# Gated cross-attention with a binary feed-forward layer: transposes by DMA, double-bank maxima, and another layout of the feed-forward part

### Which function is being tuned?

```python
# x (16, 128, 256), ctx (16, 128, 64); 32 query heads, 8 key/value heads, head size 8
def xattn(q, k, v):                       # k = v = ctx
    scores = einsum('bkgsd,bktd->bkgst', qh, kh) / sqrt(8)
    return einsum('bkgst,bktd->bkgsd', softmax(scores), vh)
def ffn(x, up_w, down_w, up_s, down_s, out_s):      # up_w (1024, 256), down_w (256, 1024)
    hidden = relu(einsum('bsd,hd->bsh', x, sign(up_w)) * up_s)
    return einsum('bsh,dh->bsd', hidden, sign(down_w)) * down_s * out_s
x = x + tanh(g_xattn) * xattn(layernorm(x), ctx, ctx)
x = x + tanh(g_ffn) * ffn(layernorm(x), ...)
```

### What does the change do?

- The stacked queries of batches 2 to 15, the keys of batches 4 to 15, the signs of both weights and all tokens of the feed-forward part are transposed by DMAs that the sync engine issues, straight from SBUF to SBUF. The PSUM copies that followed the TensorE transposes are gone. QT has four buffers instead of three.
- Scores use two tiles of two adjacent banks each. One VectorE instruction takes the maxima of two units (1,024 elements per partition).
- In the feed-forward part the statistics of all groups have their own columns, GpSimd normalises, splits and adds the outputs, XT has two buffers, the output has two pairs of banks, each bank holding two batches, and the hidden blocks use two banks while scores run and four later. Six `up` and five `down` steps of the first group stand in the loops of the last two batches and the round after them at fixed places. Outputs are written two batches at a time.

```diff
-        QT = [sb(f"QT{i}", [128, JP, G * 128], fp16) for i in range(3)]
+        QT = [sb(f"QT{i}", [128, JP, G * 128], fp16) for i in range(4)]
...
-        PS_ = [pb(f"PS{i}", [128, 512], fp32) for i in range(3)]
+        PSA = pb("PSA", [128, 1024], fp32)
+        PSB = pb("PSB", [128, 1024], fp32)
...
+            def stacked(b, r):
+
+                sp.wait_ge(lo_ready, b + 2)
+                if b > 2:
+                    sp.wait_ge(qt_ld[r], 16 * (b - 2))
+                if b >= 4:
+                    sp.wait_ge(t_done, NC * (b - 4) + 4 * r + 4)
+                sp.dma_start_transpose(QT[b % 4][:, 2 * r:2 * r + 2, :].rearrange("p a (g n) -> p (a g) n", n=128),
+                                       QS[b % 2][:, 16 * r:16 * r + 16, :, :].rearrange(
+                                           "p h c r -> p (h c r)")).then_inc(qt_ld[r], 16)
...
+            for t in range(-1, B + 1):
+                if t == -1:
+                    stacked(2, 0)
+                    stacked(2, 1)
+                if has(t, 0):
+                    shifts(t, 1)
+                    if has(t, 3):
+                        stacked(t + 3, 0)
+                if t == B - 2:
+                    tokens(0, 1)
+                if has(t, 1):
+                    shifts(t + 1, 0)
+                if t >= 0 and has(t, 3):
+                    stacked(t + 3, 1)
+                if -1 <= t <= 4:
+                    keys(t + 3)
+                if t in (8, 9):
+                    up_signs(t - 8)
+                if t in (12, 13):
+                    down_signs(t - 12)
+                if t == B - 3:
+                    tokens(0, 0)
...
             def high_queries(b):
 
                 pool.wait_ge(q_ready, 2 * b + 2)
-                pool.wait_ge(qtr_done, 2 * b - 2)
+                if b < 4:
+                    pool.wait_ge(qtr_done, 2 * b - 2)
+                else:
+                    for r in range(2):
+                        pool.wait_ge(qt_ld[r], 16 * (b - 3))
...
+            def apply_batches(n, i0, i1):
+
+                pool.wait_ge(rs2_ready, n + 1)
+                for i in range(i0, i1):
+                    b = n * GB + i
+                    last = nc.gpsimd.tensor_scalar(XN[:, i, :], X[:, b, :], MV2[:, b, 0:1], RS2[:, b:b + 1],
+                                                   ALU.subtract, ALU.mult)
+                last.then_inc(xn_ready, 1)
...
                 dve.wait_ge(s_done, u + 1)
-                nc.vector.tensor_reduce(NM[b % 2][:, c // 4, c % 2, c // 2 % 2, :], PS_[u % 3][:, :].rearrange(
-                    "p (g t) -> p g t", g=G), AX.X, ALU.max, negate=True).then_inc(max_done, 1)
+                nc.vector.tensor_reduce(NM[b % 2][:, c // 4, :, c // 2 % 2, :], PSP[u // 2 % 2][:, :].rearrange(
+                    "p (s g t) -> p s g t", s=2, g=G), AX.X, ALU.max, negate=True).then_inc(max_done, 1)
...
-                if u >= 3:
-                    pe.wait_ge(max_done, u - 2)
+                if u >= 4 and u % 2 == 0:
+                    pe.wait_ge(max_done, max_of(u - 4))
...
+            def up(g):
+
+                n, k = g // HK, g % HK
+                if k == 0:
+                    for p in range(2):
+                        pe.wait_ge(xt_ld[p], 16 * (n + 1))
...
                 for p in range(2):
                     for c in range(FC):
-                        last = nc.tensor.matmul(PS_[k % 3][:, :], UT[:, c, k * 128:(k + 1) * 128], XT[:, p, c, :],
+                        last = nc.tensor.matmul(UB[up_bank(g)], UT[:, k, c, :], XT[n % 2][:, p, :, c, :],
                                                 start=(p == 0 and c == 0), stop=(p == 1 and c == FC - 1))
                 last.then_inc(up_done, 1)
+
+            def down(g):
+
+                n, k = g // HK, g % HK
+                pe.wait_ge(hl_ready, g + 1)
...
+                    for p in range(2):
+                        last = nc.tensor.matmul(YB[n % 2][i // 2][:, i % 2 * E:i % 2 * E + E],
+                                                HP[g % 4][:, p, i * 128:(i + 1) * 128], DT[:, :, k, :],
+                                                start=(k == 0 and p == 0 and i % 2 == 0),
+                                                stop=(k == HK - 1 and p == 1), skip_group_check=True)
...
                     if t == B - 2:
-                        if c in (1, 4, 5, 6):
-                            signs({1: 0, 4: 1, 5: 2, 6: 3}[c])
+                        if c in (1, 4, 6):
+                            up({1: 0, 4: 1, 6: 2}[c])
                         if c == 7:
-                            tokens(0, 0, True)
+                            down(0)
                     if t == B - 1:
+                        if c in (0, 3, 6):
+                            up(3 + c // 3)
+                        if c in (1, 4, 7):
+                            down(1 + c // 3)
```

More of the change, by code:

```diff
@@ L141, in flamingo_kernel @@
         k_tr = sem("k_tr")
-        k_out = [sem(f"k_out{i}") for i in range(B // 2)]
+        k_out = [sem(f"k_out{i}") for i in range(2)]
+        k_ld = [sem(f"k_ld{i}") for i in range(2, B // 2)]
         st_ready, mv_ready, ve_ready, rs_ready, nb_ready = (
@@ L147, in flamingo_kernel @@
         qtr_done, qt_ready = sem("qtr_done"), [sem(f"qt_ready{i}") for i in range(2)]
+        qt_ld = [sem(f"qt_ld{i}") for i in range(2)]
         s_done, max_done = sem("s_done"), sem("max_done")
@@ new lines, in up_signs, with down_signs, tokens @@
+            def up_signs(h):
+                sp.wait_ge(sign_done, 4)
+                sp.dma_start_transpose(UT[:, 4 * h:4 * h + 4, :, :].rearrange("p k c n -> p (k c) n"),
+                                       SU[:, 4 * h:4 * h + 4, :].rearrange("p k f -> p (k f)")).then_inc(ut_ld, 16)
+            def down_signs(c):
+                sp.wait_ge(sign_done, 8)
+                sp.dma_start_transpose(DT[:, c, :, :], SD[:, c, :]).then_inc(dt_ld, 16)
+            def tokens(n, p):
+                sp.wait_ge((xh_ready, xl_ready)[p], n + 1)
+                if n >= 2 and p == 0:
+                    sp.wait_ge(up_done, HK * (n - 1))
+                sp.dma_start_transpose(XT[n % 2][:, p, :, :, :].rearrange("p i c n -> p (i c) n"),
+                                       XH[:, p, :, :].rearrange("p i f -> p (i f)")).then_inc(xt_ld[p], 16)
@@ new lines, in _ @@
+            for p in range(2):
+                tokens(1, p)
+            for n in range(NG):
+                if n < 2:
+                    for p in range(2):
+                        tokens(n + 2, p)
+                for h in range(2):
+                    if n < NG - 1:
+                        sp.wait_ge(y_ready, 2 * n + h + 1)
+                    else:
+                        sp.wait_ge(y_last, h + 1)
+                    bs = slice(n * GB + 2 * h, n * GB + 2 * h + 2)
+                    sp.dma_start(out[bs, :, :].rearrange("b s f -> s b f"), X[:, bs, :]).then_inc(stored, 16)
@@ L311, in _ @@
                     low_queries(t + 4, slice(0, QH))
-                if t == B - 3:
-                    pool.wait_ge(ve2_ready, 1)
-                    nc.gpsimd.tensor_tensor(RS2[:, :], VE2[:, :], HALF[:, 0:GB], ALU.pow).then_inc(rs2_ready, 1)
-            add_attention(B - 1)
-            for n in range(1, NG):
-                pool.wait_ge(ve2_ready, n + 1)
-                nc.gpsimd.tensor_tensor(RS2[:, :], VE2[:, :], HALF[:, 0:GB], ALU.pow).then_inc(rs2_ready, 1)
+                if t == B - 6:
+                    root_group(0)
+                if t == B - 4:
+                    apply_batches(0, 0, 2)
+                    apply_batches(0, 2, 4)
+                    high_group(0)
+                if t == B - 3:
+                    low_group(0)
+                if t == B - 2:
+                    root_group(1)
+                    apply_batches(1, 0, 2)
+                    apply_batches(1, 2, 4)
+                if t == B - 1:
+                    high_group(1)
+                    low_group(1)
+            add_attention(B - 1)
+            for n in range(NG - 1):
+                if n < NG - 2:
+                    root_group(n + 2)
+                    apply_batches(n + 2, 0, 2)
+                    apply_batches(n + 2, 2, 4)
+                    high_group(n + 2)
+                    low_group(n + 2)
+                for h in range(2):
+                    add_outputs(n, h)
         @block.scalar
@@ L375, in high_queries, with stacked_out, first_hidden, hidden @@
                                    [128, rows.stop - rows.start, 3, D])).then_inc(hi_ready, 1)
[L377 to L390, removed]
+            def stacked_out(r):
+                act.wait_ge(qtr_done, 2 + r + 1)
+                nc.scalar.copy(QT[1][:, 2 * r:2 * r + 2, :].rearrange("p a n -> p (a n)"),
+                               QBANK1[r][:, 0:1024]).then_inc(qt_ready[r], 1)
+            def first_hidden(g):
+                act.wait_ge(un_ready, 1)
+                act.wait_ge(up_done, g + 1)
+                if g >= 4:
+                    act.wait_ge(down_done, g - 3)
```

(190 more changed lines are left out.)

243 lines of the change are left out of this document (105 added, 138 removed).

### Where does the old version spend its time?

One profiled execution on the slowest core, in us unless ns is written; L12 is line 12 of the kernel. 1 busy time (PEld: TensorE's weight loads), 2 busy tenths in 40 slices (PEclk: granted clock), 3 DMA queues, 4 the chain that ended last, 5 costly groups with the idle time before them and its releaser, 6 DMA issues.

```text
span 223.7 us, 4972 instructions
## 1 busy us (share of the span) xinstructions
PE 192.9 (86%) x1809; PEld 113.9 (51%) x1809; DVE 183.4 (82%) x410; ACT 150.3 (67%) x253; POOL 98.9 (44%) x208
## 2 busy tenths in 40 slices
PE   5567969896798999999999865999789899899991
PEld 5535634453454556555555432433456466565661
DVE  7999878559999999999999997346849978978445
ACT  3375655984988798888889864349443883783760
POOL 3539776545688788888887150110310200200000
PEclk9999976999999999999999999699999999999998
DMA  4993000000000000000000000000000200201102
GB/s 99 294 360 120 1 1 4 4 6 1 1 6 1 6 3 6 6 4 4 3 6 4 4 3 1 4 1 0 3 0 0 94 3 19 76 3 47 48 3 94
DMA packets 10616, 7.54 MB, mean 34 GB/s; under 512 B 5088, under 2 KB 10336, under 8 KB 10592
## 3 DMA queue, kind: packets, MB, share of 16 engines
q1 hardware_dynamic: 8832, 6.95, 9.7%
q10 hardware_dynamic: 1760, 0.27, 0.8%
HBM read 4.86 MB, written 2.10 MB: 31 GB/s over the span
## 4 chain that ended last, share of the span: by engine, by line
PE 56%; DVE 29%; issue 6%; ACT 5%; POOL 2%; DMA 1%; ACTq 0%; DVEq 0%; POOLq 0%
PE PO L820 12%; PE PT L806 8%; PE PS L792 7%; DVE NM L598 7%; PE PQ L776 6%; PE PS L892 6%; PE PT L983 4%; PE PX L828 3%; DVE HP L592 3%; DVE YS L739 2%; DVE X L743 2%; DVE ST L558 2%; PE PO L983 2%; PE PX L983 2%; PE PX L841 2%
## 5 line engine op out<-in xcount | busy, mean ns | idle before, releaser
L426 ACT ACTIVATE P<-PT 128x512 f32<-128x512 f32 x128 | 72.4, 598 | 31.1 <-PE PT L806 29.9
L598 DVE TENSOR_REDUCE NM<-PS 128x4 f32<-128x512 f32 x128 | 83.9, 676 | 2.7 <-PE PS L792 1.8
L792 PE MATMUL PS<-KTA,QT 64*128 64x128 bf16 x512 | 46.7, 228 | 6.3 <-DVE NM L598 6.3
L806 PE MATMUL PT<-QT,KTA 64*128 64x512 f16 x128 | 44.8, 393 | 1.5 <-ACT P L426 1.5
L820 PE MATMUL PO<-P,VA 128*32 128x512 f32 x256 | 35.8, 632 | 0.0
L792 PEld LDWEIGHTS PS<-KTA,QT 64*128 64x128 f16 x512 | 29.1, 98 | 10.6 <-DVE NM L598 5.8
L892 PE MATMUL PS<-XT,UT 128*128 128x512 f16 x128 | 32.0, 380 | 0.0
L592 DVE TENSOR_TENSOR HP<-HF,HP 128x512 f16<-128x512 f32 x32 | 22.0, 688 | 11.9 <-ACT HP L399 11.7
L390 ACT ACTIVATE HF<-PS,UN 128x512 f32<-128x512 f32 x29 | 20.0, 689 | 16.7 <-PE PS L892 14.9
L258 POOL TENSOR_TENSOR X<-X,AO 128x128 f32<-128x128 f32 x32 | 13.9, 456 | 38.8 <-DVE AO L624 38.8
L806 PEld LDWEIGHTS PT<-QT,KTA 64*128 64x128 bf16 x128 | 11.9, 94 | 34.2 <-ACT P L426 17.0
(11 more groups left out here) (111 smaller groups left out, 271.1 us busy)
## 6 DMA issues: line engine op xcount, KB each, us to landing
out<-X SPq DMA_DIRECT2D x16, 128.0 KB, 1.7
X<-in_x SPq DMA_DIRECT2D x3, 512.0 KB, 10.1
UW<-in_L_ffn_up_weight SPq DMA_DIRECT2D x1, 1024.0 KB, 9.9
DW<-in_L_ffn_down_weight SPq DMA_DIRECT2D x1, 1024.0 KB, 9.9
QT<-MT SPq DMA_DIRECT2D x32, 8.0 KB
CTX<-in_ctx SPq DMA_DIRECT2D x1, 384.0 KB, 6.4
X<-in_x SPq DMA_DIRECT2D x1, 384.0 KB, 7.2
X<-in_x ACTq DMA_DIRECT2D x1, 128.0 KB, 2.6
```

The costliest lines, as they stand in the source:

```text
L426: nc.scalar.activation(P[t % 2][:, c, :], PT_[c % 2][:, :], ACT.Exp, scale=SCALE).then_inc(exp_done, 1)
L598: nc.vector.tensor_reduce(NM[b % 2][:, c // 4, c % 2, c // 2 % 2, :], PS_[u % 3][:, :].rearrange("p (g t) -> p g t", g=G), AX.X, ALU.max, ...
L792: last = nc.tensor.matmul(PS_[u % 3][:, g * 128:(g + 1) * 128], QT[b % 3][rows, c // 2, g * 128:(g + 1) * 128], KTA[rows, b, c // 2 * 128: ...
L806: nc.tensor.matmul(PT_[c % 2][:, :], KTA[rows, b, c // 2 * 128:c // 2 * 128 + 128], QT[b % 3][rows, c // 2, :], start=True, stop=True).the ...
```

### How fast was the old version?

| | |
|---|---|
| median time | 226.52 us |
| profiled execution: time, span | 225.59 us, 223.7 us |
| PE / DVE / ACT / POOL busy | 192.9 / 183.4 / 150.3 / 98.9 us |
| 65 to 105 us, 40 us of attention: PE, DVE, ACT, POOL busy | 39.17, 38.99, 34.27, 33.36 us |
| 136 to 150 us, the passage: PE, DVE, ACT, POOL | 11.49, 7.52, 6.36, 2.41 us |
| 150 to 165 us: PE, DVE, ACT, POOL | 13.81, 9.68, 8.11, 2.79 us |
| 185 to 205 us: PE, DVE, ACT, POOL | 19.37, 16.68, 11.48, 1.38 us |

### Did it help?

Faster: a run takes 6.2% less time than it did.

The kernel after takes 213.25 us (median; 211.15 to 216.97) against 226.29 us before: ratio 0.938, 95% interval 0.930 to 0.946. The span of the profiled execution fell from 223.7 to 210.5 us. Ratios and intervals compare fast runs alone, while the medians are of all runs, so that the two do not divide exactly, and the profiles of the kernel with queries alone by DMA and of the one with the feed-forward steps behind the loop are of slow runs.

The account below looks back on a forecast made before the run. The prediction took VectorE as the fullest engine in mid-attention and TensorE's pace plus transposes and waits as the feed-forward part's time. 226.5 less 7 (attention), 13 (joints) and 5 (early steps) gave 201.5 us; it predicted 201, range 188 to 218.

Parts of the forecast that it names:

- VectorE sets the pace of the attention: Mid-attention: without the copy and with double maxima, a batch takes 6.0 us, 0.5 us saved over 14 batches: 7 us.
- The joints of the feed-forward part: Feed-forward part: most token transposes and waits between groups for normalised tokens and output banks go, saving 13 us.
- Six up and five down steps in the last attention batches: Last two attention batches: steps moved there, where TensorE also loses weight transposes, save about 5 us net.
- A transposing DMA might take 5 us and queue with the shifts: Attention's DMA queue: over 10 us a batch, 257 us in total; slower by over 1% had chance 0.10.
- The sum: Whole kernel: 226.5 - 7 - 13 - 5 = 201.5 us, predicted as 201 us, range 188 to 218.

### Why the time was in the range and twelve microseconds above the forecast

The main cause of the 13 us is that the transposes of keys and queries left the engines, above all in the first batches. Before, 48 key transposes and their six copies out of PSUM stood in order among the first scores, maxima and exponentials, from 23 to 50 us, three of the six on the bank of the query transposes. The kernel before with the keys alone transposed by DMAs took 219.5 us beside 226.9, and its whole 6.3 us in the profile were there when the output of batch 4 was copied. With keys and queries by DMA it took 216.3 us beside 228.0, ratio 0.945, where the full change has 0.938; the queries alone gave 0.988. The signs and tokens by DMA as well gave 0.940. The maxima over two banks are worth about 3 us more (216.75 us for the new kernel with one-bank maxima), and the new feed-forward part, placed as it is, takes about as much away: the new kernel with one-bank maxima has 0.9525 and the old feed-forward part with all transposes by DMA 0.940.

The granted clock does not explain the gain of the start: from 10 to 30 us it was 1.00 in the kernel before and 0.50 in the new one, whose start was the shorter; from 32 to 36 us it was 0.50 in both.

The Trainium skill, page "TensorE: Matmul & The Clock Gate", Part 4, says that a transpose on TensorE puts its output in PSUM and needs a copy after it. The traces agree: each eight transposes were followed by a copy of about 0.69 us on VectorE or 1.01 us on ScalarE. At the start of the kernel before they show engines waiting in this order, ScalarE up to 3.12 us for TensorE; how the cost divides between transposes and copies is open.

Point by point:

- *VectorE sets the pace of the attention; without the copy and with double maxima a batch goes from 6.5 to 6.0 us, 7 us in all.* This step failed. With the query transposes by DMA and VectorE's copy gone, the period stayed at 6.53 us; from 65 to 105 us TensorE's weight loads waited 13.7 instead of 6.5 us for the exponentials, and ScalarE 11.0 instead of 5.1 us for the shifted scores. VectorE's busy share was not the limit. The waits point to the chain of TensorE and ScalarE around the two banks of shifted scores, but no run had more banks there, so this is argued and not shown. Only the double maxima shortened the period clearly, to 6.26 us against 6.46 us with one-bank maxima in the same kernel, where 6.0 was forecast; a pair takes 1.21 us, as forecast (1.2). From batch 4 to 12 even this gain was lost, as two steps there, in one of which VectorE prepared factors of the feed-forward part, took 4.6 us more than their periods.
- *The start.* The forecast said nothing of it and multiplied a steady period by 14. There the largest part lay: ScalarE's copy of batch 4's output out of PSUM began at 66.9 instead of 75.9 us.
- *The joints of the feed-forward part give 13 us.* The mechanism was right, the size was not. From the copy of batch 15's output to the last group of `down` products, 60.9 us became 49.0. Before, 59 of 64 half steps (one up or one down, 0.87 us) were left there (51.3 us, so 9.5 us over), after, 51 (44.4 us, 4.6 us over): 4.9 us from the joints, a difference and no measurement of its own. With the tokens transposed by DMA but the old layout it stayed at 60.6 us. The rest of the 11.9 us is work that had been done earlier.
- *Six up and five down steps in the last attention batches give 5 us net.* Wrong in sign (the loop holds eight and six). With these steps behind the loop the kernel took 209.9 us, 0.917 of the kernel before instead of 0.938. Batches 13 to 15 took 34.1 us with them and 21.8 without. They stand at fixed places of in-order engines: TensorE's first `up` waited for the second token transpose and held the exponentials back by 5.17 us. Timeline of the new kernel:

```profile
128.53 1.23 SPq L252 DMA_TRANSPOSE XT<-XH  x1
...
131.71 1.86 PE L952 MATMUL PSA<-XT,UT 128*128 128x512 f16 x4 [2.35 <-issue]
133.51 0.60 PE L894 MATMUL PT<-QT,KTA 64*128 64x512 f16 x2
...
134.15 0.60 ACT L569 ACTIVATE P<-PT 128x512 f32<-128x512 f32 x1 [5.17 <-PE PT L894]
```

- *A transposing DMA might take 5 us and queue with the shifts.* It took 3.1 us and stayed hidden in the steady part, as forecast for 3 us or less.
- *The sum.* 201 us was forecast with 188 to 218, 213.25 measured. The range held it, but the parts did not: one unforeseen gain of 9 us made up for much of three that were too large or had the wrong sign. Steps were missed, not only sized wrongly, and that the time fell in the range was in part luck.

My first explanation of the outcome, that the feed-forward part carries the gain, also fell with the run that moved only queries and keys. That the 4.86 us of normalisation on GpSimd hold up batch 13 was seen in the trace, but with it on VectorE the time was 212.3 us: the 3.0 us won at batch 13 were lost at batch 11.

Open: the intervals of the all-DMA kernel (0.931 to 0.949) and of the new kernel with one-bank maxima (0.944 to 0.961) overlap, so the cost of the new feed-forward layout is known only as roughly that of the difference, 1%. How much of the start is the keys' TensorE time, their copies or the shared bank was not taken apart.

### What carries over to other kernels?

An engine that is 97% busy need not set the pace: take its work away in one run, and see whether the period moves or the work turns into waits. Read the first and last rounds by themselves; one-off work in the order of a pipelined loop can cost more than its own time on any one engine (here 6.3 us for the keys, whose six groups of transposes took TensorE 0.62 us each). Work put early into another stage pays only if it is ready at its place, since an in-order engine makes everything behind it wait.

### What did the runs show of the hardware?

- VectorE's subtraction of two SBUF operands (128x512) takes 0.69 us, but the longest of the 32, the first of the three merged in the last row of the first fence, took 2.61 us, while GpSimd subtracted two SBUF operands itself. Timelines of VectorE and GpSimd in the new kernel:

```profile
167.62 0.69 DVE L692 TENSOR_TENSOR HP<-HF,HP 128x512 f16<-128x512 f32 x1 [1.01 <-ACT HP L546]
...
169.36 5.95 DVE L692 TENSOR_TENSOR HP<-HF,HP 128x512 f16<-128x512 f32 x3 [1.04 <-ACT HP L546]
```

```profile
169.30 2.13 POOL L391 TENSOR_TENSOR XH<-XN,XH 128x1024 f16<-128x1024 f32 x1
171.39 3.38 POOL L397 TENSOR_TENSOR X<-X,YS 128x512 f32<-128x512 f32 x2
```

  The Trainium skill, page "GPSIMD Engine Reference", section Specifications, says that GpSimd shares its SBUF interfaces with VectorE and contends with VectorE instructions of two SBUF inputs. The trace agrees, with 2.61 against 0.69 us.
- One transposing DMA of 256 KB from SBUF to SBUF is issued in 1.23 us and lands after 3.1 us.
- The kernels with queries and keys by DMA and with all transposes by DMA have the same instructions in the first batches. The granted clock from 10 to 30 us was 1.00 (the 2.4 GHz level) in the first and 0.50 (the 1.2 GHz level) in the second, though TensorE had been busy for 5.2 and 5.1 us of the 10 us before. The copy of batch 0's output began at 38.57 and 39.92 us, and that of batch 4's at 67.15 and 68.50: in these two profiles the lower clock at the start goes with 1.35 us.
